# Stage-0 low-rank weight chunks: one transfer of 128 partitions each, or two of 64 on two issuing engines

### Which function is being tuned?

```python
# layer 0
c = layernorm(ada_emb) * ln_gamma + ln_beta
h = gelu(c @ W1 + bias1)
w = h @ W2 + bias2                       # W2: 256 x 8192
a1, b1, a2, b2 = [t.reshape(B, D, R) for t in split(w, 4)]
mid = gelu(x @ base_down + (x @ a2) @ b2^T)
x = 2 * x + mid @ base_up^T + (mid @ b1) @ a1^T
# layer 1
w_be = normalised top-2 softmax of gate(means of x over three parts of the sequence)
x = x + sum_e w_be * mask_e * (gelu(x @ ew1[e] + eb1[e]) @ ew2[e] + eb2[e]) \
      + gelu(x @ sw1 + sb1) @ sw2 + sb2
```

### What was edited?

Each of the four stage-0 chunks is moved by two transfers of 64 partitions. SyncE issues partitions 0 to 63 at the place where it issued the whole chunk; ScalarE issues partitions 64 to 127 of all four chunks right behind w1 and aux, ahead of its first table load. Both halves add 16 to the chunk's semaphore, and TensorE waits for 32 in stage 0. The chunks of stage 1 are as before.

```diff
             def load_w2(stage, c):
-                sp.dma_start(w2s[stage][:, c, :], w2[stage, c, :, :]).then_inc(s_w2[stage][c], 16)
+                rows = slice(0, P // 2 if stage == 0 else P)
+                sp.dma_start(w2s[stage][rows, c, :],
+                             w2[stage, c, rows, :]).then_inc(s_w2[stage][c], 16)
...
             act.dma_start(w1s[:, :, :], w1).then_inc(s_w1, 16)
             act.dma_start(auxs[:, :], aux).then_inc(s_aux, 16)
+            for c in range(CHUNKS):
+                act.dma_start(w2_0[P // 2:P, c, :],
+                              w2[0, c, P // 2:P, :]).then_inc(s_w2[0][c], 16)
             a.preload_act_table(ACT.Sqrt)
...
             def rank_side_a(stage, c):
-                pe.wait_ge(s_w2[stage][c], 16)
+                pe.wait_ge(s_w2[stage][c], 32 - 16 * stage)
...
             def rank_side_b(stage, lh):
-                pe.wait_ge(s_w2[stage][2 + lh], 16)
+                pe.wait_ge(s_w2[stage][2 + lh], 32 - 16 * stage)
```

### What does the profiler show before the change?

One profiled execution on the slowest core, in us unless ns is written; L12 is line 12 of the kernel. 1 busy time (PEld: TensorE's weight loads), 2 busy tenths in 40 slices (PEclk: granted clock), 3 DMA queues, 4 the chain that ended last, 5 costly groups with the idle time before them and its releaser, 6 DMA issues.

```text
span 313.0 us, 3917 instructions
## 1 busy us (share of the span) xinstructions
PE 307.9 (98%) x1530; PEld 252.3 (81%) x1530; DVE 139.8 (45%) x223; ACT 172.1 (55%) x288; POOL 1.4 (0%) x22
## 2 busy tenths in 40 slices
PE   8999999999999999999999999999999999999995
PEld 8676788888888888888888888888888888888884
DVE  2277698757445415346241554143371423322332
ACT  3566699754657463665536565445756354453630
POOL 1000000000000000000000000000000000000000
PEclk9999999999999999999999999999999999999999
DMA  7999500006122300032200224010010000000101
GB/s 281 415 412 417 234 3 0 2 0 193 75 69 80 121 0 2 23 111 71 66 1 0 69 67 135 0 69 0 0 69 0 0 0 3 0 0 0 69 0 67
DMA packets 6514, 24.46 MB, mean 78 GB/s; under 512 B 728, under 2 KB 984, under 8 KB 5472
## 3 DMA queue, kind: packets, MB, share of 16 engines
q1 hardware_dynamic: 6336, 23.92, 20.7%
q10 hardware_dynamic: 160, 0.30, 0.3%
HBM read 22.12 MB, written 2.10 MB: 77 GB/s over the span
## 4 chain that ended last, share of the span: by engine, by line
PE 96%; DVE 1%; issue 1%; ACT 0%; DVEq 0%; POOL 0%; POOLq 0%
PE down_ps L736 15%; PE down_ps L738 15%; PE down_ps L737 15%; PE up_ps L738 14%; PE up_ps L737 14%; PE up_ps L736 14%; PE down_ps L755 2%; PE up_ps L743 2%; PE up_ps L854 1%; PE up_ps L834 1%; PE down_ps L793 1%; PE up_ps L836 0%; PE up_ps L844 0%; PE up_ps L840 0%; DVE eff L507 0%
## 5 line engine op out<-in xcount | busy, mean ns | idle before, releaser
L702 DVE TENSOR_TENSOR h_lo<-act_out,h_hi 128x1024 fp32r<-128x1024 f32 x48 | 58.8, 1225 | 146.2 <-ACT act_out L377 146.2
L376 ACT ACTIVATE h_hi<-up_ps,bias_sel 128x512 fp32r<-128x512 f32 x64 | 44.2, 690 | 81.6 <-PE up_ps L738 81.2
L736 PE MATMUL up_ps<-x_hi,wa_lo 128*128 128x512 f32 x128 | 49.9, 390 | 0.0
L738 PE MATMUL up_ps<-x_lo,wa_hi 128*128 128x512 f32 x128 | 49.8, 389 | 0.0
L737 PE MATMUL up_ps<-x_hi,wa_hi 128*128 128x512 f32 x128 | 49.8, 389 | 0.0
L738 PE MATMUL down_ps<-h_lo,wa_hi 128*128 128x512 f32 x128 | 49.8, 389 | 0.0
L736 PE MATMUL down_ps<-h_hi,wa_lo 128*128 128x512 f32 x128 | 49.8, 389 | 0.0
L737 PE MATMUL down_ps<-h_hi,wa_hi 128*128 128x512 f32 x128 | 49.8, 389 | 0.0
L377 ACT ACTIVATE act_out<-up_ps,bias_sel 128x512 f32<-128x512 f32 x64 | 43.6, 682 | 0.0
L376 ACT ACTIVATE h_hi<-up_ps,par 128x512 fp32r<-128x512 f32 x32 | 22.0, 689 | 30.1 <-PE up_ps L738 29.8
L737 PEld LDWEIGHTS down_ps<-h_hi,wa_hi 128*128 128x128 f32 x128 | 24.0, 188 | 5.1
(11 more groups left out here) (135 smaller groups left out, 337.0 us busy)
## 6 DMA issues: line engine op xcount, KB each, us to landing
landing<-experts SPq DMA_DIRECT2D x20, 512.0 KB, 4.2
w<-w SPq DMA_DIRECT2D x8, 1024.0 KB, 14.5
x<-xT SPq DMA_DIRECT2D x4, 512.0 KB, 15.9
yT<-x SPq DMA_DIRECT2D x7, 256.0 KB, 2.0
par<-small SPq DMA_DIRECT2D x1, 313.0 KB, 4.2
w1s<-w ACTq DMA_DIRECT2D x1, 256.0 KB, 4.4
base_w<-base SPq DMA_DIRECT2D x1, 256.0 KB, 8.4
w1s<-base SPq DMA_DIRECT2D x1, 256.0 KB, 21.3
```

The lines of the kernel that those rows point to most:

```text
L376: a.activation(h_hi[:, g % RING, j, :], src, ACT.Gelu_apprx_tanh, **bias(j))
L702: v.tensor_tensor(h_lo[:, g % RING, :, :], act_out[:, g % 2, :, :], h_hi[:, g % RING, :, :].bitcast(fp32), ALU.subtract).then_inc(s_split, 1)
L736: mm(dst, w_lo, v_hi, start=start, stop=False)
L738: return mm(dst, w_hi, v_lo, start=False, stop=stop)
```

### How fast was the old version?

| what | value |
|---|---|
| time, median of 3 runs | 314.85 us (314.73 to 314.92) |
| profiled execution, its own time | 314.77 us |
| its span in the profile | 313.0 us |
| TensorE busy | 307.9 us, 98% of the span |
| ScalarE busy | 172.1 us, 55% |
| VectorE busy | 139.8 us, 45% |
| moved by transfers | 24.46 MB, 78 GB/s on the mean |

### What happened to the run time?

The kernel now needs 3.7% more time.

The changed kernel takes 326.4 us (326.1 to 326.5) against 314.83 us: the ratio is 1.0368, 95% interval 1.0355 to 1.038, or 11.6 us more. The profiled execution has a span of 324.6 us against 313.0, so it shows the same 11.6 us.

A forecast was written before the change was run, and what follows sets the result against it. It took the first 18 us, with chunk 2's landing before TensorE is full, as the bound. TensorE's delay of +1.05 or +0.5 us, weighted to +0.8, gave 315.65 us, 314.7 to 316.4 in 8 of 10 cases.

The forecast's parts named there:

- The step that failed: the rate: Transfers from 3 us on: about 420 KB per us, so order decides when anything lands, not the number of issuers.
- the sum: Chunk 2's landing: 4.55 MB at 14.2 or 4.3 MB at 13.65, TensorE +1.05 or +0.5; weighted +0.8 us.
- the step that chunk 3 lands as before: Stage-0 transfers: chunk 3 lands unchanged, at the same sum of bytes.
- The rival that was named: Queues: chunk 2 still through after about 4.0 MB, landing at 12.95; 314.9 us; within 0.2% had 0.36.
- The order of the queues: ScalarE's halves run ahead through chunk 3; alternating by row, chunk 2 lands at 14.2, by bytes at 13.65.
- Nothing behind the prelude absorbed the delay: Behind chunk 2's start: TensorE shows no transfer wait and is busy 98% of the span, so nothing absorbs the delay.
- the slack that was said: ScalarE: four issues end near 3.6, table load near 4.9, rstd starts at 6.09, so the issues cost nothing.

### Why was the prediction wrong?

**The main cause.** The change lost 11.6 us mainly because each transfer of the low-rank weight chunks of stage 0 wrote only partitions 0 to 63 or only 64 to 127. While such transfers were under way, from 4 to 22 us, the 16 DMA engines were busy all the time and moved 245 GB/s, against 411 before. With the written partitions alone changed, to every second one for each of the two transfers, and the same number, size, queues and reading of DRAM, the rate was 398 GB/s and the time 318.5 us instead of 326.4 (two executions, 316.9 and 320.1). With the reading of DRAM alone changed the rate was 243 GB/s and the time 327.2 us. With both halves on SyncE's queue it was 225 GB/s and 326.4 us. With two queues, but all 128 partitions in every transfer (half of the columns each), it was 402 GB/s and 316.6 us. So neither the second queue, nor the number of rows in a transfer, nor the place in DRAM is the cause of the low rate; which partitions one transfer writes is. The Trainium skill ("SBUF — State Buffer", section "Door 1: The DMA port swizzle") states that partitions 0 to 63 reach 8 of 16 ports and 64 to 127 the other 8, with an asymptote of about 218 GB/s instead of 436. The traces lie somewhat above the lower of these figures: 225 GB/s with the halves one behind the other on one queue, 245 with two. That a port is what limits is the page's account, and the runs here show only the rates. By the same map every second partition reaches all 16, which agrees with the 398 GB/s of such transfers. The map alone does not settle the changed kernel, in which a lower and an upper half were in flight together and had all 16 ports between them: it moved 245 GB/s all the same, and why it did not come nearer to 411 no run here shows.

**The step that failed: the rate.** The prediction said that the transfers move about 420 KB per us whoever issues them, and that only the order matters. The first half of that was read from full-width transfers, and carried over to transfers of another shape. It held, but for a dip, for the second issuer (402 GB/s with two queues) and failed for the shape (245 GB/s). Nothing in the sum had a term for it. With it fell the step that chunk 3 lands as before: TensorE took chunk 3 at 25.7 us instead of 15.6. The rival that was named, an order of the queues that costs nothing, would have made the kernel less slow than forecast, and it was far slower.

**The sum as it was.** The path up to the first product with x accounts for nearly all of it, in the traces:

| term | from | us |
|---|---|---|
| two queues, at nearly the full rate | chunk 2 starts at 15.18 (every second partition) instead of 13.18 (before) | 2.0 |
| lower rate of the halves | 21.46 (changed) instead of 15.18 | 6.3 |
| lower clock of TensorE | chunk 2 to first product with x: 29.13 - 21.46 = 7.67 instead of 17.89 - 13.18 = 4.71 | 3.0 |
| the rest, behind it | 11.6 - 11.24 | 0.4 |

The first two come from different kernels and are a split by subtraction; that they add up to the 8.28 us between 13.18 and 21.46 is so by construction. The clock term is a difference of direct readings of the same instructions.

**The order of the queues.** The prediction said that ScalarE's queue, which has no base weights in it, would run ahead, and that chunk 2 would wait for SyncE's half until 4.55 MB had moved, at 14.2. The direction was right. In the kernel with every second partition the half landed at 15.13, after some 4.7 MB by the slices (with 0.95 us from the last byte to the landing, as in the kernel before): 2.0 us late instead of 1.05. The amount moved was nearly right: 0.13 MB more than was said is some 0.3 us at 420 KB per us. The rest of the miss is the rate: by 14 us that kernel had moved 4.61 MB and the one before 4.83, and half of this difference arose from 4 to 6 us, where the slices are 346 and 328 GB/s against 368 and 418. The Trainium skill ("DMA: Bandwidth & Descriptors", section "Queues, rings and completion order") says that each DMA engine takes turns between its queues by packets; ScalarE's lead fits this, but no trace here shows the single turns. With halves of the columns the cost of two queues was 1.8 us in time, and it was chunk 1 that came late (TensorE took it at 11.48 instead of 10.40), not chunk 2. There a dip from 4 to 7 us and the later pieces that ran ahead had about equal parts in it, by an estimate from the slices.

**The clock.** The prediction left TensorE's clock out. While TensorE waited for chunk 0, idle from 9.0 to 12.1 us, the granted clock went from 1.00 to 0.50, that is from 2.4 to 1.2 GHz, and it stayed there until about 28 us, though TensorE was busy again for much of that time:

```profile
8.00:10.00 2.00, 0.98 (x8) 0.79 (x8) 1.27 (x3) 1.73 (x4) 0.00 (x0) 1.00 1.02 266
10.00:12.00 2.00, 0.00 (x0) 0.00 (x0) 1.05 (x3) 1.46 (x2) 0.00 (x0) 0.85 1.01 250
12.00:14.00 2.00, 1.89 (x17) 0.76 (x17) 0.00 (x0) 0.00 (x0) 0.00 (x0) 0.50 1.08 249
...
26.00:28.00 2.00, 2.00 (x34) 1.58 (x27) 1.00 (x3) 0.30 (x2) 0.00 (x0) 0.50 0.98 408
28.00:30.00 2.00, 2.00 (x12) 1.54 (x11) 0.72 (x2) 2.00 (x4) 0.00 (x0) 0.88 1.02 424
```

These are stretches of the changed kernel; the last three numbers are the granted clock, the share of the DMA engines' time and GB/s. The 3.0 us of the low clock were checked with 34 more products of ones in the waits: in its profiled execution the clock stayed at 1.00, and the same path took 4.61 us (without the added products on it) instead of 7.67. As a repair this did not work: 328.1 us on the median. The reason is open, as the executions of 327.9 to 329.1 us have no trace; the one with a trace took 325.1.

**What was right.** Nothing behind the prelude absorbed the delay: 11.24 us late at the first product with x became 11.6 at the end. ScalarE's issues cost nothing in the end, though the slack that was said was not there: the four took 2.94 us and not 1.8, and the table load behind them ended at 6.06, 0.2 us after the other input of the layer norm's square root (rstd) was ready, which TensorE's wait for chunk 0 until 12.1 hid.

### What carries over to other kernels?

A transfer that has to be split is split by columns or by every second partition, not into a lower and an upper half of the partitions: here the halves moved 245 GB/s on two queues, the other splits 395 to 402. Splitting over two queues brought nothing in any form here, since the transfers were at the full rate before (411 GB/s). It cost 1.8 us at the least: later pieces overtook the one that was waited for, and the rate dipped as the second queue set in. A delay before the compute-bound part also has the price of the clock in it: price the idle time that it makes, here 3.0 us on top of 8.3.

### What did the runs show of the hardware that was not expected?

- A DMA engine's busy share does not tell its rate: 1.02 at 245 GB/s and 1.02 at 402 GB/s, over the same 18 us.
- Two transfers of 64 partitions each can come near the full rate together: 395 and 398 GB/s with even and odd partitions. The Trainium skill ("SBUF — State Buffer", section "Can I just issue two DMAs to hit both halves?") says that only one transfer spanning all 128 partitions reaches all ports, and that two at once, one on each half, were measured only 6% faster than one. For a split into lower and upper half the runs agree (245 GB/s on two queues, 9% above the 225 on one). Transfers of even and of odd partitions hold only 64 each but run from one end to the other, and they stay within 4% of the 411 GB/s of before.
- Where a second queue starts beside the first, the rate dips for two or three us even with full-width transfers (305, 250 and 356 GB/s from 4 to 7 us, against 368, 418 and 434 before). What makes the dip stays open; no run isolated it.
